# Four one-hot tiles a turn in an adjacency build, and a router with its logits and table writes arranged another way

**Profile.** The page is one execution under the profiler, slowest core; times in us unless marked ns, Lnnn a source line. Parts: engine busy times, 40 slices in busy tenths (PEclk is TensorE's granted clock), DMA queues, the critical chain, the costliest instruction groups (busy, mean ns, idle before and its releaser), DMA issues. The chain is left out here.

```text
span 2802.6 us, 36158 instructions
## 1 busy us (share of the span) xinstructions
PE 2582.9 (92%) x13712; PEld 1673.2 (60%) x13712; DVE 1115.7 (40%) x2349; ACT 576.3 (21%) x1082; POOL 447.5 (16%) x390
## 2 busy tenths in 40 slices
PE   5787998999999999998999998999999769999998
PEld 4566764555554444443655558756955358887786
DVE  7788206000046565653423237304732322322232
ACT  1111102211102333333221013202400112222222
POOL 0000000000004666667000000000000012222222
PEclk7888999999999999999999999999999879999999
DMA  2000202111000000101210202000000755225444
GB/s 80 1 1 12 57 1 61 42 58 33 12 0 1 1 1 1 34 1 29 56 34 29 79 22 58 18 0 9 20 1 23 265 196 185 96 90 179 176 178 152
DMA packets 55245, 160.44 MB, mean 57 GB/s; under 512 B 12822, under 2 KB 38929, under 8 KB 52081
## 3 DMA queue, kind: packets, MB, share of 16 engines
q1 hardware_dynamic: 44268, 90.96, 9.2%
q0 software_dynamic: 10864, 67.91, 8.3%
HBM read 124.97 MB, written 37.39 MB: 58 GB/s over the span
## 5 line engine op out<-in xcount | busy, mean ns | idle before, releaser
L603 PE MATMUL job_banks<-F,weights 128*128 128x417 f32 (+1 forms) x1056 | 380.5, 523 | 15.5 <-DMA weights<-in_m_w 5.8
L603 PEld LDWEIGHTS job_banks<-F,weights 128*128 128x128 f32 x1056 | 203.3, 193 | 190.6 <-issue 181.0
L1729 DVE TENSOR_REDUCE R<-job_banks 125x1 f32<-125x417 f32 x360 | 194.3, 586 | 146.2 <-PE job_banks L917 145.5
L787 PE MATMUL job_banks<-hstage 125*128 125x100 bf16 x2160 | 154.7, 234 | 58.2 <-DVE hstage L1593 52.9
L917 PE MATMUL job_banks<-R,F 64*125 64x417 f32 x720 | 168.1, 546 | 23.2 <-DVE R L1762 11.0
L787 PEld LDWEIGHTS job_banks<-hstage 125*128 125x128 bf16 x2160 | 125.9, 113 | 82.5 <-DVE hstage L1593 81.7
L603 PE MATMUL job_banks<-R,F 125*128 125x417 f32 (+1 forms) x444 | 158.6, 512 | 1.8 <-ACT F L1166 1.2
L951 PE MATMUL job_banks<-F,R 64*125 64x417 f32 x720 | 157.6, 514 | 1.8 <-DVE R L1729 1.8
L1130 PEld LDWEIGHTS job_banks<-kstage,R 128*128 128x128 f32 x1344 | 155.0, 195 | 5.0 <-DVE kstage L2024 1.5
L1130 PE MATMUL job_banks<-kstage,R 128*128 128x128 f32 x1344 | 155.2, 278 | 1.1 <-DVE kstage L2024 1.1
L1070 PE MATMUL job_banks<-weights,F 128*125 128x192 f32 x800 | 147.5, 332 | 6.0 <-DMA TC<-in_gat_w 4.8
(11 more groups left out here) (372 smaller groups left out, 3526.6 us busy)
## 6 DMA issues: line engine op xcount, KB each, us to landing
R<-in_down SPq DMA_DIRECT2D x4, 3072.0 KB, 11.0
R<-in_up SPq DMA_DIRECT2D x4, 3072.0 KB, 18.4
F<-in_down SPq DMA_DIRECT2D x4, 3072.0 KB, 11.7
F<-in_up SPq DMA_DIRECT2D x4, 3072.0 KB, 19.3
weights<-in_wqkv SPq DMA_DIRECT2D x12, 384.0 KB, 3.0
R<-in_gat_wt POOLq DMA_DIRECT2D x1, 4608.0 KB, 14.8
X<-in_x SPq DMA_DIRECT2D x1, 3750.0 KB
x_dram<-X POOLq DMA_DIRECT2D x1, 3750.0 KB, 20.2
```

Source lines behind the costliest of these rows:

```text
L603: mm = nc.tensor.matmul(jp[s][0:m, c, 0:n], lhs(s, k), rhs(k, at, n), start=(k == 0), stop=(k == kts - 1))
L787: mm = nc.tensor.matmul(sets[b % 2][:, k, 0:4 * PER], hot_src[s][:, k * TL:k * TL + P], hot_dst[s].rearrange("p q d -> p (q d)"), start=Fa ...
L1729: V.tensor_reduce(peaks[:, t, h, c:c + 1], banks[0:TL, bank + h, 0:CW], AX.X, ALU.max).then_inc(S["turn_used"], 1)
```

**Timings so far.**

| | before |
|---|---|
| median of 3 runs | 2803.48 us (2803.11 to 2805.05) |
| the profiled execution's own time | 2804.4 us |
| span of the profiled execution | 2802.6 us |
| mean granted TensorE clock | 0.961 |
| TensorE busy (matmul) | 2582.9 us, 92% |
| TensorE weight load busy | 1673.2 us, 60% |
| VectorE busy | 1115.7 us, 40% |
| ScalarE busy | 576.3 us, 21% |
| GpSimd busy | 447.5 us, 16% |
| moved by DMA | 160.44 MB, 57 GB/s |

**Reference program.**

```python
def _gcn(x, W, b, row, col, ew):          # block 1, two layers; 20000 edges, 1250 nodes
    x = x @ W
    deg = segment_sum(ew, col) + 1.0
    dinv = rsqrt(deg)
    norm = dinv[row] * ew * dinv[col]
    agg = segment_sum(norm[:, None] * x[row], col)
    return agg + (dinv * dinv)[:, None] * x + b

# block 4
logits = _gelu(x @ w1 + b1) @ w2 + b2     # 768 -> 384 -> 8
routing = softmax(logits)
topv, topi = top_k(routing, 2)
sparse = sum(one_hot(topi, 8) * topv[..., None], axis=-2)
sparse = sparse / (sum(sparse) + 1e-8)
z = _gelu(einsum('bsh,ehd->bsed', x, down_w) + down_b)     # d = 1024
expert_out = einsum('bsed,edh->bseh', z, up_w)
moe_out = einsum('bseh,bse->bsh', expert_out, sparse)
return _layer_norm(x + moe_out, gamma, beta)
```

**Patch.** In the adjacency loop there are four one-hot buffers and four tiles a turn, so a bucket's tiles are rounded up to a multiple of four, no longer of two. The padding of the edge arrays grows to three tiles. The small one-hots move to another place in on-chip memory.

In the router the stream table is written by the SyncE queue ahead of the sum table (it was GpSimd's), the base table and the weights of expert 1 are issued after the first gather of rows has landed and after the two gates' columns, and the logits are made with 125 tokens stationary and 8 columns moving, in part between the chunks of the third job. The bias of the logits comes from a matmul.

```diff
-PAD = ET + 1
+PAD = ET + 3
+TURN = 4
...
-        hot_src = [hs[s][:, :].bitcast(BF16)[0:TL, 0:N + 4] for s in range(2)]
-        hot_dst = [hs[s][:, :].bitcast(BF16)[0:TL, 1600:1600 + 4 * PER].rearrange("p (q d) -> p q d", q=4)
-                   for s in range(2)]
+        hot_src = [hs[s // 2][:, :].bitcast(BF16)[0:TL, s % 2 * 1280:s % 2 * 1280 + N + 4] for s in range(TURN)]
...
+        hot_dst = [F1[0:TL, at_ + 2 * s * PER:at_ + 2 * (s + 1) * PER].bitcast(BF16).rearrange("p (q d) -> p q d", q=4)
+                   for s in range(TURN)]
...
                 sp.wait_ge(S["stream_ready"], 1)
+                sp.dma_start(stream_dram.rearrange("(p t) d -> p t d", t=TT), t0).then_inc(S["stream_saved"], 16)
                 sp.dma_start(sum_dram.rearrange("(p t) d -> p t d", t=TT)[:, :, 0:D], t0).then_inc(S["sum_made"], 16)
+                E.skip("gates")
+                sp.wait_ge(S["route_ready"], 1)
+                sp.wait_ge(S["gates_ready"], 1)
+                sp.dma_start(sum_dram.rearrange("(p t) d -> p t d", t=TT)[:, :, D:D + 2], two_gates).then_inc(S["sum_made"], 16)
+                sp.wait_ge(S["x_gathered"], 16)
                 sp.wait_ge(S["base_ready"], 1)
                 sp.dma_start(base_dram.rearrange("(p t) d -> p t d", t=TT), xt).then_inc(S["base_made"], 16)
-                E.skip("gates")
                 for t in E.JD:
                     t.wait(sp)
                 expert_weights(1, [(w_down[1], A["down"][1]), (w_up[1], A["up"][1])])
-                sp.wait_ge(S["route_ready"], 1)
-                sp.wait_ge(S["gates_ready"], 1)
-                sp.dma_start(sum_dram.rearrange("(p t) d -> p t d", t=TT)[:, :, D:D + 2], two_gates).then_inc(S["sum_made"], 16)
...
                 with pe.Fori(first, end) as turn:
-                    for s in range(2):
-                        pe.wait_ge(S[f"pair_hot{s}"], turn)
+                    for s in range(TURN):
+                        pe.wait_ge(S[f"tile_hot{s}"], turn)
...
-                jobs(3, KD, f0)
-                job(lambda s, k: wm2[:, k, :], 3, on(f1), m=8, weights=False)
-                E.wait_all_out()
-                unit([(lambda bank, t=t: bank[0:TL, t * 8:t * 8 + 8], ys[0][0:8, tok(t)]) for t in range(TT)])
+                jobs(2, KD, f0)
+                s = E.next_job()
+                b = E.next_unit()
...
+                logits = up[b][0:TL, 0:8 * TT].rearrange("p (t e) -> p t e", t=TT)
+                nc.tensor.matmul(logits, col("m_b2", rows=8).to_broadcast([8, TL]),
+                                 ident[0:8, 0:8].rearrange("p (o c) -> p o c", o=1).to_broadcast([8, TT, 8]), start=True, stop=False,
+                                 skip_group_check=True)
+
+                def add_logits(tiles, ks):
+                    for t in tiles:
+                        for k in ks:
+                            mm = nc.tensor.matmul(logits[:, t, :], f1[:, k, tok(t)], wm2[:, k, :], start=False, stop=(k == 2),
+                                                  skip_group_check=True)
+                    return mm
+
+                for c, (at, n) in enumerate(CH):
+                    for k in range(KD):
+                        mm = nc.tensor.matmul(jp[s][:, c, 0:n], slot_w(s, k), f0[:, k, bass.ds(at, n)], start=(k == 0),
+                                              stop=(k == KD - 1))
+                    E.JD[s].inc(mm)
+                    if c == 1:
+                        E.JO[1 - s].wait(pe)
+                        add_logits(range(TT), (0, 1))
+                        pe.wait_ge(S[f"job_out{s}"], E.JO[s].value() + 1)
+                        add_logits(range(3), (2,))
+                for c, tiles in ((2, (3, 4, 5)), (3, (6, 7, 8, 9))):
+                    pe.wait_ge(S[f"job_out{s}"], E.JO[s].value() + c)
+                    mm = add_logits(tiles, (2,))
...
-                take(lambda s, bank, at, n: move(ys[0][0:8, bass.ds(at, n)], bank[0:8, :], ACT.Identity, bias=col("m_b2", rows=8)))
...
-            then(V.tensor_scalar(more, iota[0:BUCKETS, 0:2 * HALF:2], ends[:, 1:2], None, ALU.is_lt))
+            then(V.tensor_scalar(more, iota[0:BUCKETS, 0:ET:TURN], ends[:, 1:2], None, ALU.is_lt))
...
-                    for s in range(2):
+                    for s in range(TURN):
...
-                        dve.wait_ge(S[f"pair_used{s}"], turn)
+                        dve.wait_ge(S[f"hot_used{s}"], turn)
                         V.tensor_scalar(hot_src[s][:, 0:N], iota[0:TL, :], srcf[:, bass.ds(e, 1)], None, ALU.is_equal)
                         parts4 = w4[:, bass.ds(e, 1), :].rearrange("p o q -> p q o").to_broadcast([TL, 4, PER])
                         V.scalar_tensor_tensor(hot_dst[s], here, dstf[:, bass.ds(e, 1)], parts4, ALU.is_equal,
-                                               ALU.mult).then_inc(S[f"pair_hot{s}"], 1)
+                                               ALU.mult).then_inc(S[f"tile_hot{s}"], 1)
...
-                pool.wait_ge(S["stream_ready"], 1)
-                pool.dma_start(stream_dram.rearrange("(p t) d -> p t d", t=TT), t0).then_inc(S["stream_saved"], 16)
```

More of the change, by code:

```diff
@@ L154 @@
         "fc1": (3, 0), "att": (0, 1), "alpha": (0, 3 * TT), "agg0": (6, 0),
-        "m_w1": (3, 0), "gates": (1, 1)}
+        "m_w1": (3, 0), "gates": (0, 1)}
 class Side:
@@ L241, in build @@
                  "w_full0", "w_full1", "consts_in", "edges_in", "x_in", "small_in", "wu_in", "dve_chain", "edges_cast",
-                 "edges_turned", "ranges_ready", "ranges_turned", "pairs_ready", "pairs_turned", "bounds_ready", "bias_turned", "bias_rows", "pair_hot0",
-                 "pair_hot1", "pair_used0", "pair_used1", "set_done", "w_taken", "n_taken", "side_done", "side_used",
+                 "edges_turned", "ranges_ready", "ranges_turned", "pairs_ready", "pairs_turned", "bounds_ready", "bias_turned", "bias_rows", "tile_hot0",
+                 "tile_hot1", "tile_hot2", "tile_hot3", "hot_used0", "hot_used1", "hot_used2", "hot_used3", "set_done", "w_taken", "n_taken", "side_done", "side_used",
                  "row_normal", "diagonal_in", "deg_root", "root_inverted", "gcn_w_in", "gcn_w2_in",
@@ L407, in build @@
         ends = F1[0:BUCKETS, at_ + 2:at_ + 4]
-        more = F1[0:BUCKETS, at_ + 4:at_ + 4 + HALF]
+        more = F1[0:BUCKETS, at_ + 4:at_ + 4 + ET // TURN]
         at_ += 4 + HALF
@@ L411, in build @@
         bounds = F1[0:1, at_ + 4 * BUCKETS:at_ + 7 * BUCKETS].bitcast(I32)
-        assert at_ + 7 * BUCKETS <= KD * N
+        at_ += 7 * BUCKETS
+        hot_dst = [F1[0:TL, at_ + 2 * s * PER:at_ + 2 * (s + 1) * PER].bitcast(BF16).rearrange("p (q d) -> p q d", q=4)
+                   for s in range(TURN)]
+        at_ += 2 * TURN * PER
+        assert at_ <= KD * N
         tri = kst[0:BUCKETS, 2 * GH:2 * GH + BUCKETS]
         zrow = kst[0:1, 600:856].bitcast(BF16)
-        hot_src = [hs[s][:, :].bitcast(BF16)[0:TL, 0:N + 4] for s in range(2)]
-        hot_dst = [hs[s][:, :].bitcast(BF16)[0:TL, 1600:1600 + 4 * PER].rearrange("p (q d) -> p q d", q=4)
-                   for s in range(2)]
+        hot_src = [hs[s // 2][:, :].bitcast(BF16)[0:TL, s % 2 * 1280:s % 2 * 1280 + N + 4] for s in range(TURN)]
         sets = [jp[s].rearrange("p b c -> p (b c)")[:, 0:TT * WIDE].rearrange("p (k c) -> p k c", k=TT) for s in range(2)]
@@ L789, in _ @@
                                                   skip_group_check=True)
-                        mm.then_inc(S[f"pair_used{s}"], 1)
+                        mm.then_inc(S[f"hot_used{s}"], 1)
                 for c in range(3):
@@ L1088, in _ @@
             if BLOCKS > 3:
-                jobs(3, KD, f0)
-                job(lambda s, k: wm2[:, k, :], 3, on(f1), m=8, weights=False)
-                E.wait_all_out()
-                unit([(lambda bank, t=t: bank[0:TL, t * 8:t * 8 + 8], ys[0][0:8, tok(t)]) for t in range(TT)])
+                jobs(2, KD, f0)
+                s = E.next_job()
+                b = E.next_unit()
+                E.W[s].add(16)
+                E.W[s].wait(pe)
+                E.JO[s].wait(pe)
+                E.TO[b].wait(pe)
+                logits = up[b][0:TL, 0:8 * TT].rearrange("p (t e) -> p t e", t=TT)
[21 more added lines that the diff above has]
+                    mm = add_logits(tiles, (2,))
+                E.JO[s].add(3)
+                E.TD[b].inc(mm)
+                E.TO[b].add(1)
                 pe.wait_ge(S["chosen"], 1)
@@ L1489, in _ @@
                 V.memset(mneg[:, b:b + 1], 0.0).then_inc(S[f"unit_out{b}"], 1)
-                V.memset(nb[:, b:b + 1], 0.0).then_inc(S[f"pair_used{b}"], 1)
             V.memset(zrow, 0.0)
-            for s in range(2):
+            for s in range(TURN):
                 V.memset(hot_src[s][:, N + 1:N + 4], 0.0)
-                V.memset(hot_src[s][:, N:N + 1], 1.0)
+                V.memset(hot_src[s][:, N:N + 1], 1.0).then_inc(S[f"hot_used{s}"], 1)
             V.memset(spread, 1.0).then_inc(S["spread_set"], 1)
@@ L1537, in _ @@
```

(11 more changed lines are left out.)

**Estimate beforehand.** The prediction took VectorE as the busier engine in the adjacency loop and the router as one chain. It summed 2803.5 - 8 (loop) - 15 (router) = 2780.5 us and predicted 2780 us, range 2765 to 2793.

**After the run.**

| | before | after |
|---|---|---|
| median (4 runs each) | 2803.3 us (2802.99 to 2805.05) | 2778.62 us (2777.16 to 2779.85) |
| the profiled execution's own time | 2804.4 us | 2779.85 us |
| its span | 2802.6 us | 2778.0 us |
| TensorE busy | 2582.9 us | 2573.1 us |
| VectorE busy | 1115.7 us | 1117.9 us |

The account below looks back on a forecast made before the run.

Parts of the forecast that it names:

- VectorE's wait for free buffers goes: Adjacency loop: four buffers remove most of VectorE's 29.3 us wait for TensorE; perhaps 20 us come back, net 8 us less.
- loop overhead: Adjacency loop: part of VectorE's idle time reappears as this, so of 29 us perhaps 20 come back.
- Rounding up to four tiles: Adjacency loop: turns of four make 58 turns and 232 tiles; sixteen more tiles cost about 12 us.
- Third block of the router's weights in time: Router: TensorE's 5.82 us stand for the late third weight block goes, as the stream table is no longer written then.
- New logits: Router: 31 short matmuls, some 23 within the third job at 0.12 us or more; 4.5 us on the chain, gain 4 us.
- First gather faster with the loads behind it: Router: first gather falls from 12.2 us to some 5 us with base table and expert 1's weights held back, gain 7 us.
- Stalls in the expert loop: Expert loop: base table and expert 1's weights now load while experts run, charged with 2 us of stalls.
- The way to a slower kernel: VectorE's wait stays, 16 tiles cost 12 us, late loads hold experts 20 us, against 17 us gained: 2818 us; slower: 0.03.

**Why the prediction came out near the time, and which of its steps failed.**

The prediction was 2780 us, 8 us less from the adjacency loop and 15 us less from the router, with 2 us of stalls in it. The kernel took 2778.62 us. The total was near by luck: two steps that missed by some 25 us each, the gain of the loop and the stalls of the expert loop, missed in opposite ways.

**The main cause.** The kernel is faster because four one-hot buffers let VectorE, which bounds the adjacency loop, run almost without a gap: its idle time in the loop fell from 50.9 to 12.6 us. With the adjacency part alone the kernel took 2766.4 us, 38 us (1.3%) less than the kernel before in runs beside it. With the whole change and four tiles a turn, but two buffers, it took 2827.18 us, and the loop ended 11.7 us later than in the kernel before. So the buffers do it, and the longer turn only costs.

The rest of the change takes 12 us of the 38 back. With the adjacency part, the new logits and all tables and weights issued as before the kernel took 2767.18 us. With the stream table's write moved from the GpSimd to the SyncE queue it took 2784.43 us, 17.3 us more. With the base table and expert 1's weights then held back behind the first gather it is the changed kernel at 2778.62 us, 4 to 6 us less again. These are steps in one order and not the price of each part by itself. The loads held back with the stream table on the GpSimd queue were not run. In the changed kernel the base table was issued when the stream and sum tables were already written, so there the late issue of the base table and the weights should be enough for most of the stall.

**VectorE's wait for free buffers goes: right, its size too small.** "Of 29 us perhaps 20 come back, as part of the idle time reappears as loop overhead: net 8 us less." The loop gave 35.4 us. The step that failed is the idle time that was to reappear as loop overhead. Not only did the wait for TensorE fall (26.3 to 2.6 us between 20 and 250 us): the idle time with no releaser, ahead of a bucket's first tile, fell too (17.0 to 4.1 us), where it was expected to grow. With two buffers and four tiles a turn it was 17.3 us again, so it hangs on the buffers. A reading that fits, not tested by itself: when VectorE is held at a wait for a buffer, it comes late to its table reads at the next bucket, and when the buffers are free it has done them ahead. Over the whole loop VectorE's idle time fell by 38.3 us, where the prediction counted only the 29.3 us of waits that had a releaser, and its busy time rose by 2.8 us. Between 100 and 160 us it was busy 51.86 us before and 60.00 us after, so all idle time went there, 13.6% of the stretch.

**Rounding up to four tiles: right.** 58 turns and so 232 tiles were forecast, at a price of 12 us, and the page has 232. At 0.69 us a tile the 16 more cost 11 us, and with two buffers, where nothing is won for them, the loop took 11.7 us longer.

**Third block of the router's weights in time: right.** TensorE waited 5.82 us for it before and not at all after. It landed in 6.4 us in place of 18.3 us once the stream table was no longer written beside it. With the stream table's queue as the only difference it was 3.6 against 20.3 us. This gain and the 17.3 us above come from the same move.

**New logits: sized too high.** 4 us were forecast, from 0.12 us a matmul, with 23 of them in the middle of the third job. In the traces the stage became 1.2 us shorter (24.56 to 23.34 us). Each float32 product stands as two rows of the profile; the 46 rows of those 23 products took 6.39 us, over twice the 2.8 us of the forecast, and the tail 1.90 us. Timed with all tables and weights as before, no gain could be told from the noise.

**First gather faster with the loads behind it: right in kind.** 12.2 us before, 6.5 us after, where 5 us were forecast. The router as a whole gave 15.6 us. 2.0 us of them lie between the logits and the gather, in no step of the prediction, and their cause stays open.

**Stalls in the expert loop: the step that failed most.** "I charge 2 us of stalls." They were some 26 us: 24.82 us of TensorE waiting for expert 1's weights, and 1.7 us by which the first products of the next slot were slower (12.62 us against 10.88 us). The granted clock had fallen to 0.50, the lower level of 1.2 GHz, in the stall. Two things were missed. Expert 0 has one slot of 128 tokens only. In the kernel before, work on it begins at 2268.8 us and that on expert 1 at 2293.4 us, so expert 1's weights are wanted 25 us after expert work begins. In the changed kernel they were issued 1.2 us before it began, behind the base table, and the last of them landed 50.3 us later. And a table of 125 partitions on the SyncE queue goes over about a third of the DMA engines (share 0.34 at 129 GB/s), so each table holds back a part of every load behind it for 30 us or more. Before the change the stream table went over all engines, on the other queue, the base table followed the sum table at once, and the weights came 12 us early. Cutting the base table's write into 120 and 5 partitions took 8.1 us off (2770.54 us). That is about a third of the stall, so the few engines are one part of it; that the rest is the late issue is argued from the bytes (10 MB in 26 us) and not tested. Issuing the weights ahead of the base table only moved the stall to the rows of the third slot (27.96 us there, 2784.45 us in all).

**The way to a slower kernel** named the late table and weights with 20 us; they cost 26. Its other half, that VectorE's wait stays while the extra tiles cost 12 us, did not come, and that is why the kernel did not end slower.

**What to carry to other kernels.**

- When two engines hand tiles to each other through two buffers, compare the busy time of the slower one with the length of the stretch, rather than add up its waits for the other engine. The difference is nearer to what more buffers can give: here it was 50.9 us of the loop, of which 38.3 went, and the waits for TensorE were only 29.3 us of it.
- Before a load is held back to clear the way for another, work out from the trace when its first user wants it, with the smallest share of work that the data allow (one slot here), and how long everything ahead of it in the queue takes.
- A DMA moved to another queue is not the same DMA: look at the engines' busy share while it runs alone. A share near a third, as with the 125 partitions here, is a sign that its shape leaves engines idle, and a load that needs all of them waits behind it.

**What the runs showed of the hardware.**

- Writes of 125 partitions to DRAM ran at a DMA share of 0.30 to 0.34 and 124 to 129 GB/s on the SyncE queue. With the stream table's write on the GpSimd queue beside the sum table's the share was 1.03. The Trainium skill, DMA: Bandwidth & Descriptors, section "Why a DMA increments its semaphore by 16 and not by 1", says that a transfer uses the largest number of engines up to 16 that divides its outer dimension, which is 5 for 125 partitions, and names an exception: some direct copies of the GpSimd queue use all 16 engines. The shares of 0.30 to 0.34 agree with the rule and that of 1.03 with the exception.
- All engines busy does not mean the rate of a weight load. Weight loads went at 378 GB/s with a share of 0.94, once the base table cut into 120 and 5 partitions had landed; while it was written beside them it was 262 GB/s at 0.97. The stream and sum tables together, with no expert's weights beside them, went at 270 GB/s at 1.03. Why the writes fill the engines' time with fewer bytes was not examined.
- 9.8 KB of gates, issued behind the tables and weights, landed up to 54 us later (2208.77 to 2262.9 us). A small transfer pays the queue of the large ones ahead of it.
- A queue can stand in issuing: with the stream and sum tables ahead of it, the issue of the base table took SyncE's queue 39.41 us, and expert 1's weights were issued behind that.
